# Fold products of 64 weight columns for either half of the partitions, 32 key columns each

### What does this kernel compute?

```python
x = x + attn(layernorm(x), W_spec, W_decay, b_decay, freqs, W_out)   # a complex scan over 512 tokens
# the second layer, on h = layernorm(x), x: (8, 512, 128)
q = einsum('bnd,de->bne', h, w_q)                    # 128 -> 16 * 128
q = (q - mean(q, (0, 1))) * rsqrt(var(q, (0, 1)) + 1e-5) * gamma + beta   # over all 4096 tokens
q = q.reshape(b, n, 2, 8, 128).transpose(2, 0, 1, 3, 4)
sim = einsum('pbnhd,hkpd->pbnhk', q, keys)           # 2 * 8 sets of 32 keys
# top 8 of each half, top 8 of their sums, the experts of those pairs: gelu(h . down) * softmax, times up
x = x + ffn
```

### What does the change do?

Each fold product of 128 weight columns becomes two of 64 weight columns, one writing partitions 0 to 63 and one partitions 64 to 127 of the bank. Each reads the 32 key columns of its own set. Before, the product of set i of a chunk read the keys of sets i to 3 and wrote their columns too, which the later products wrote again.

```diff
                     for i in range(CHUNK):
                         j = k * CHUNK + i
-                        m = pe.matmul(wide_p[k][:, i * NK:CHUNK * NK], wqT[:, j, :],
-                                      keysA[:, j:(k + 1) * CHUNK, :].rearrange("p j k -> p (j k)"), start=True, stop=True)
+                        for d in (slice(0, D // 2), slice(D // 2, D)):
+                            m = pe.matmul(wide_p[k][d, i * NK:(i + 1) * NK], wqT[:, j, d], keysA[:, j, :], start=True, stop=True)
                     m.then_inc(fold_mm, 1)
```

### What does the profiler show before the change?

One profiled execution on the slowest core, in us unless ns is written; L12 is line 12 of the kernel. 1 busy time (PEld: TensorE's weight loads), 2 busy tenths in 40 slices (PEclk: granted clock), 3 DMA queues, 4 the chain that ended last, 5 costly groups with the idle time before them and its releaser, 6 DMA issues.

```text
span 134.4 us, 3264 instructions; the slowest of 8 cores (133.4 to 134.4 us)
## 1 busy us (share of the span) xinstructions
PE 107.2 (80%) x1074; PEld 90.0 (67%) x1074; DVE 114.1 (85%) x644; ACT 77.2 (57%) x175; POOL 69.4 (52%) x119
## 2 busy tenths in 40 slices
PE   5999987979999999999999999052002997679991
PEld 5997984968988989778889443040002995656990
DVE  1759899999998979893694899999999999999940
ACT  4049516386887759579154352918992023999601
POOL 4316486999989998686092595393006231100000
PEclk9999999999999999999999999975555799999998
DMA  4489999970000000000000000000000000000011
GB/s 124 141 238 312 304 304 298 360 268 7 2 0 2 0 0 7 0 0 0 0 0 5 2 0 0 0 2 0 2 0 0 7 5 0 5 0 0 5 39 39
DMA packets 3472, 8.34 MB, mean 62 GB/s; under 512 B 512, under 2 KB 1024, under 8 KB 3072
## 3 DMA queue, kind: packets, MB, share of 16 engines
q1 hardware_dynamic: 3168, 8.01, 19.0%
q10 hardware_dynamic: 288, 0.13, 0.4%
HBM read 7.88 MB, written 0.26 MB: 61 GB/s over the span
## 4 chain that ended last, share of the span: by engine, by line
PE 42%; DVE 38%; ACT 12%; POOL 3%; issue 2%; DVEq 0%; POOLq 0%; ACTq 0%
DVE bidx L1182 8%; PE pair_bank L319 7%; PE low_bank L382 5%; DVE eprod L1216 4%; PE out_bank L369 4%; DVE best L1175 4%; DVE posu L1197 4%; PE low_bank L393 3%; DVE X L1247 3%; ACT distance L773 3%; PE out_bank L370 3%; ACT X L778 3%; PE out_bank L580 3%; DVE state L1080 3%; DVE st L999 3%
## 5 line engine op out<-in xcount | busy, mean ns | idle before, releaser
L557 PE MATMUL pair_bank<-Yw,X 128*128 128x48 f16 (+2 forms) x256 | 7.9, 190 | 11.7 <-DVE X L1247 11.7
L833 POOL TENSOR_TENSOR rs<-ve,half_pow 128x4 f32<-128x4 f32 (+2 forms) x12 | 14.5, 1208 | 3.9 <-DVE ve L1017 2.0
L319 PE MATMUL pair_bank<-wc,xT_sb 128*128 128x256 f32 x64 | 16.2, 381 | 0.0
L557 PEld LDWEIGHTS pair_bank<-Yw,X 128*128 128x128 f16 x256 | 7.6, 101 | 12.1 <-DVE X L1247 12.0
L634 ACT ACTIVATE scaled<-pair_bank,rs 128x256 f32<-128x256 f32 x30 | 12.1, 472 | 5.9 <-PE pair_bank L319 5.1
L369 PE MATMUL out_bank<-out_w_sb,gcos 128*128 128x128 f32 x60 | 12.2, 285 | 2.3 <-POOL gcos L884 2.3
L999 DVE BATCH_NORM_STATS2 st<-x_sb 128x6 f32<-128x128 f32 x60 | 13.5, 279 | 0.2
L644 ACT ACTIVATE xn<-x_sb,sh,rs 128x128 f32<-128x128 f32 x30 | 12.3, 485 | 2.3 <-POOL sh L837 2.3
L884 POOL TENSOR_TENSOR gcos<-state,table 128x256 f32<-128x256 f32 x16 | 11.4, 729 | 3.2 <-DVE state L1080 2.4
L369 PEld LDWEIGHTS out_bank<-out_w_sb,gcos 128*128 128x128 f32 x60 | 9.1, 191 | 4.4 <-POOL gcos L884 3.6
L319 PEld LDWEIGHTS pair_bank<-wc,xT_sb 128*128 128x128 f32 x64 | 11.1, 190 | 1.0
(11 more groups left out here) (229 smaller groups left out, 297.2 us busy)
## 6 DMA issues: line engine op xcount, KB each, us to landing
x_sb<-x SPq DMA_DIRECT2D x8, 256.0 KB, 6.3
xT_sb<-xT SPq DMA_DIRECT2D x8, 256.0 KB, 6.8
key_sb<-key_w SPq DMA_DIRECT2D x1, 1296.0 KB, 12.1
wq_sb<-query_w SPq DMA_DIRECT2D x1, 1024.0 KB, 14.4
expert_sb<-expert_w SPq DMA_DIRECT2D x1, 1024.0 KB, 16.7
out_dram<-bias SPq DMA_DIRECT2D x2, 128.0 KB, 2.0
out_w_sb<-out_w SPq DMA_DIRECT2D x1, 128.0 KB, 5.4
w_in<-in_w ACTq DMA_DIRECT2D x1, 96.0 KB, 3.5
```

What stands on the lines that cost most here:

```text
L319: m = pe.matmul(spec_p[c], xT_sb[:, g, c * P:(c + 1) * P], wc[:, :], start=True, stop=True)
L557: ins = pe.matmul(o[:, 0:w], hot(m, b * TB + t), Yt[:, first:first + w], start=(h == 0), stop=(h == 1))
L833: ins = pool.tensor_tensor(rs[:, k, c], ve[:, k, c], half_pow[:, c], ALU.pow)
```

### How long did it take before?

| | before |
|---|---|
| time, median of 3 runs | 136.86 us (136.86 to 137.04) |
| profiled execution: time | 136.25 us |
| profiled execution: span of the slowest core | 134.4 us |
| TensorE busy | 107.2 us (80%) |
| VectorE busy | 114.1 us (85%) |
| ScalarE busy | 77.2 us (57%) |
| GpSimd busy | 69.4 us (52%) |
| fold products of line 497 | from 69.5 to 73.8 us of the span |

### Did it help?

The kernel now needs 0.53% less time.

| | before | after |
|---|---|---|
| time, median of 6 runs each | 136.94 us (136.60 to 137.08) | 136.17 us (135.90 to 136.39) |
| ratio after to before | | 0.9947, 95% interval 0.9930 to 0.9964 |
| profiled execution: time | 136.25 us | 136.15 us |
| profiled execution: span of the slowest core | 134.4 us | 134.4 us |
| span, median of the 8 cores | 134.1 us | 133.8 us |

The changed kernel is faster by 0.5%. The spans of the two profiled executions hide it, since what lies ahead of the fold stage differs from execution to execution: the first scaled key came at 68.47 us before and at 68.87 us after on the cores shown.

What follows compares the result with a forecast made beforehand. The prediction took TensorE to bound the fold stage: 64 x 0.055 = 3.5 us against 32 x 0.111 = 3.55 us, a gain of 0 to 0.1 us, so likeliest 136.8 us, range 135.8 to 137.4 us.

Steps and rivals of the forecast that it cites:

- TensorE bounds the stage: Fold products: TensorE's chain of waits runs without a gap, so a saving shifts the end almost one for one.
- the weight load sets the pace and not the columns: Inside a chunk: loads follow every 0.111 us, 3.55 us for four chunks; taking away moving columns alone frees nothing.
- the falling clock: Fold stage: too little streaming halves the clock, some 3 us run twice as slow, about 139 us; chance of slower 0.20.
- 64 passes of 64 weight columns take 0.055 us each: Fold products: pace taken from the tables' transposes, 3.5 us in all, a gain of 0 to 0.1 us.
- if the 0.055 us were streaming: Fold products: passes with 32 columns could run at some 0.03 us, giving 1.6 us back, near 135.3 us.
- The likeliest case: Whole kernel: half the load, twice as often, ending at 136.8 us; chance of within 0.2% 0.50.
- ScalarE's keys and copies stay as they are: Around the fold products: ScalarE's copies and the scaled keys are unchanged by the change.

### Why the change gained half a per cent, and the prediction had next to nothing

The main cause of the result: two products of 64 weight columns for different halves of the partitions run side by side on TensorE. Two passes start 0.007 us apart and the next two 0.058 us later, where one pass of 128 weight columns took 0.111 us. With 32 such pairs in place of 32 single passes, 32 x (0.111 - 0.058) = 1.70 us of TensorE's time go. With the eight passes of one half put ahead of those of the other, and nothing else changed, the gain was gone: 136.69 us against 136.55 us before, ratio 1.0013 (0.9999 to 1.0027), and the stage, from ScalarE's first key scaling to VectorE's first index, took 7.17 us where the change has 6.45 and the kernel before 7.05. The Trainium skill, page "TensorEngine Tiling (Array Packing)", Key Properties, says that tiles of the array are independent and load weights and multiply in parallel; the trace agrees, with starts 0.007 us apart.

Of the 1.70 us the stage gave 0.60. The rest was given back in two places.

The first is the wait for scaled keys. The second of the four chunks can't start before ScalarE has scaled its keys, which was so before the change too: its first load came 0.96 us after that of the first chunk in both kernels (69.48 and 70.44 us before, 69.88 and 70.84 us after), each time 0.07 us behind ScalarE's last scaling. So all that the first chunk gained, 8 x (0.111 - 0.058) = 0.42 us, was lost; 0.33 us of it show as TensorE standing still from 70.54 to 70.87 us.

The second is the gaps between products of 64 and of 128 weight columns. In the loads after, two of 128 columns begin at 71.46 us and the next form only at 71.88, 0.42 us for what takes 2 x 0.111; sixteen of 64 columns begin at 71.88 us and the next form at 72.47, 0.59 us for what takes 8 x 0.058. That is 0.20 us on the way in and 0.12 us on the way out. The way in is on the path ahead of the third and fourth chunks, the way out behind the second (0.15 us, from 70.84 to 71.46) and the third (0.12 us), 0.67 us together. The gap behind the fourth chunk costs nothing: the last similarities begin 0.05 us behind ScalarE's copy of that chunk, which ends at 73.86 us, and VectorE begins its last search 0.03 us after their copy, at 74.73 us. The chain of waits after has these searches and the ones before them in one row of eight, which hangs on the first. 1.70 - 0.42 - 0.67 = 0.61 us, and 0.60 were measured.

With the similarities between the chunks in halves too, so that the form doesn't change there, the stage was 0.69 us shorter and the kernel took 135.17 us, ratio 0.9899 (0.9879 to 0.9919) to before, though its fourth chunk then waited some 0.13 us for keys that hang on GpSimd's last power. The same section of the Trainium skill's page says that a change of the tiling mode, not of the tile alone, drains TensorE; the trace agrees, with 0.20 and 0.12 us.

The measured 136.17 us lies inside the range that was stated, 135.8 to 137.4 us, but the working did not lead there. It had next to nothing to gain, and what happened was a gain of 1.70 us on TensorE of which 1.10 us came back by a wait and by gaps that the prediction did not name. That the range held is in good part luck.

The steps of the prediction, one by one:

- That TensorE bounds the stage, its chain running through the fold products without a gap, so that a saving shifts the end almost one for one. Behind the stage this held: the stage is 0.60 us shorter, what follows takes 58.94 us against 58.93, and the time fell by 0.77 us (0.5 to 1.0 by the interval), which has the 0.60 in it. Within the stage it did not hold for the first chunk, since the second one's start hung on ScalarE's keys already.
- That the weight load sets the pace and not the columns, so that columns left out alone free nothing. This held for the pace. With the columns alone left out, the stage was 7.05 us on four cores, as before. But the kernel was slower, 138.20 us against 136.55, since on the other four cores the granted clock fell to half within the stage. The prediction had the falling clock as its way to slower and gave it to the whole change; in the profile after, the clock is 1.00 through the stage on every core. Its price, about 139 us, was not its own sum either: some 3 us at half the pace add 3 to 136.9. With the columns alone left out the worst core's stage grew by 1.75 us, from 7.05 to 8.80.
- That 64 passes of 64 weight columns take 0.055 us each, 3.5 us as against 3.55, for a gain of 0 to 0.1 us. This is the step that failed. The pace was taken from the tables' transposes, four passes every 0.22 us. With 128 columns to stream these too run two at a time, two passes every 0.11 us, paced by streaming: with the fold products in halves and all columns read, pairs came every 0.11 us for 128 columns and 0.08 us for 96. Taken as a pace for one pass it looks like that of a load of 64 columns alone, which happens to be 0.058 us. In the fold products 32 columns are streamed, the load sets the pace, and two loads run at once: 0.029 us a pass.
- That, if the 0.055 us were streaming, passes could run at some 0.03 us, which gives 1.6 us back and 135.3 us. The pace was right, the time was not, because the sum took all 1.6 us to the end and had neither the wait for the scaled keys (0.42 us) nor the gaps between the forms (0.67 us). The likeliest case, 136.8 us, and this one, 135.3, lie on either side of the 136.17 measured.
- That ScalarE's keys and copies stay as they are. They did, and so the keys held the second chunk where it was.

Each of the two parts alone is worth little or less than nothing. The halves with all columns streamed as before: stage 6.90 us, ratio 0.9997 (0.9977 to 1.0016), as streaming 128 and 96 columns, 0.11 and 0.08 us, is longer than the load. The own columns with 128 weight columns: no gain where the clock held. Together the streaming falls under the load, and the loads run two at a time.

### What carries over to other kernels?

Where f32 products of few moving columns are paced by their weight loads, split the weights into two halves of 64 columns for the lower and upper partitions and issue them in turn; keep products between them in the same form, since the gaps at each change of form cost 0.67 of 1.70 us here; and look first at which products start only when another engine is done, as what is gained ahead of them is lost. Take the pace of a form from the starts of its single passes, not from a mean, and ask whether loads or streaming set it before it is used for another shape. Before columns that nobody reads are taken out, look at the granted clock of that stretch on every core.

### What was not expected of the hardware?

- Going from two passes of 128 weight columns to passes of 64 left 0.20 us idle at the loads, and going back 0.12 us; with all in one form the next load followed 0.02 to 0.08 us behind the last.
- With passes of 128 weight columns and 32 moving ones, one every 0.111 us, in place of 128, 96, 64 and 32 moving ones at the same pace, the clock fell to 1.2 GHz at about 72 to 73 us on four of eight cores of one execution, while TensorE's row had shown it busy for 2.50 of 2.50 us up to 72.2 us. The busy share doesn't show how many columns are streamed. What in these passes the chip goes by was not tried, nor why the changed kernel, with as few columns a pass but twice the pace, held its clock.
- With all passes of one half issued first, starts of a second row began after five of the first row's eight, 0.26 us after its first. Passes of different halves thus overlap even when they are not neighbours in the program. The starts there name no half, but the tables' transposes name their line: the program has two passes of line 342 and two of line 343 for one half, then the same for the other, and the trace has four of line 342 (13.48 us), then four of line 343 (13.70 us), then four of line 342 again (13.92 us). The second half's passes of line 342 thus start ahead of the first half's of line 343. The Trainium skill, page "TensorE: Matmul & The Clock Gate", section "The mechanism", has matmuls start strictly in program order; for products that write different halves of the partitions these traces speak against it.
